# Keeping the gated product in its PSUM bank until both parts are rounded from it

### What is the reference?

```python
x1 = silu(einsum('td,eid->tei', xf, w1))      # 64 experts of 64, and a shared one of 256
x3 = einsum('td,eid->tei', xf, w3)
y  = einsum('tei,eid->ted', x1 * x3, w2)
routed = einsum('ted,te->td', y, comb)        # comb: softmax of the top 6 scores, else 0
shared = silu(xf @ w_sg.T) * (xf @ w_su.T) @ w_sd.T
return routed + shared
```

### What was edited?

The SBUF tensor `hid` is gone. DVE writes the product back over x3 in its PSUM bank; ScalarE reads the high part's input there, one pair after the product instead of two, and DVE reads the low part's input there. TensorE may start the next x3 in a bank only after the low part (`s_lo`), where it waited for the product (`s_h`). Banks, their order, and the places of the attention steps are as before.

```diff
-        hid = sb("hid", [P, HID_SLOTS, GT])
...
-                nc.scalar.activation(hid_hi[:, k, :], hid[:, k, :], ACT.Copy).then_inc(s_hi, 1)
+                nc.scalar.activation(hid_hi[:, k, :], x3_ps[:, X3_SLOT[q], 0:GT], ACT.Copy).then_inc(s_hi, 1)
...
-                after(dve, s_lo, last_use(HID_SLOT, g, q))
-                nc.vector.tensor_tensor(hid[:, HID_SLOT[q], :], x3_ps[:, X3_SLOT[q], 0:GT], factor,
-                                        ALU.mult).then_inc(s_h, 1)
+                hid = x3_ps[:, X3_SLOT[q], 0:GT]
+                nc.vector.tensor_tensor(hid, hid, factor, ALU.mult).then_inc(s_h, 1)
...
-                nc.vector.tensor_tensor(hid_lo[:, k, :], hid[:, k, :], hid_hi[:, k, :].bitcast(F32),
+                nc.vector.tensor_tensor(hid_lo[:, k, :], x3_ps[:, X3_SLOT[q], 0:GT], hid_hi[:, k, :].bitcast(F32),
                                         ALU.subtract).then_inc(s_lo, 1)
...
-                after(pe, s_h, last_use(X3_SLOT, g, q))
+                after(pe, s_lo, last_use(X3_SLOT, g, q))
...
-HI_LAG, LO_LAG = 2, 1
+HI_LAG, LO_LAG = 1, 1
```

### Where does the old version spend its time?

One profiled execution on the slowest core, in us unless ns is written; L12 is line 12 of the kernel. 1 busy time (PEld: TensorE's weight loads), 2 busy tenths in 40 slices (PEclk: granted clock), 3 DMA queues, 4 the chain that ended last, 5 costly groups with the idle time before them and its releaser, 6 DMA issues.

```text
span 1835.3 us, 30722 instructions
## 1 busy us (share of the span) xinstructions
PE 1703.0 (93%) x7808; PEld 1381.3 (75%) x7808; DVE 1557.0 (85%) x2986; ACT 845.8 (46%) x1475; POOL 1020.8 (56%) x1104
## 2 busy tenths in 40 slices
PE   5999999999579999999999999999999999999998
PEld 4888888888467777777777777777777777777777
DVE  7888788888468898889889898989889888889898
ACT  2111111111145555556656555556656555556554
POOL 6666666655045455555556555555556555555555
PEclk9999999999689999999999999999999999999999
DMA  2010000000044554454544454444544454454453
GB/s 91 27 37 27 28 27 28 27 10 9 16 102 91 119 114 101 104 119 99 118 102 107 106 121 101 112 104 100 116 105 109 101 120 97 100 122 98 112 112 84
DMA packets 104239, 157.14 MB, mean 86 GB/s; under 512 B 11060, under 2 KB 101428, under 8 KB 104216
## 3 DMA queue, kind: packets, MB, share of 16 engines
q1 hardware_dynamic: 104216, 156.87, 36.7%
HBM read 146.49 MB, written 10.32 MB: 85 GB/s over the span
## 4 chain that ended last, share of the span: by engine, by line
PE 67%; DVE 12%; issue 12%; ACT 4%; POOL 4%; DMA 1%; DVEq 1%; ACTq 0%; POOLq 0%; SPq 0%
PE u_ps L911 6%; PE u_ps L913 6%; PE u_ps L912 6%; PE x_ps L1047 5%; PE x_ps L1037 5%; PE x_ps L1038 4%; PE y_ps L1079 4%; PE x_ps L1051 4%; PE x_ps L1043 4%; PE x_ps L1044 4%; PE y_ps L1077 4%; PE y_ps L1076 4%; POOL scaled L456 3%; PE u_ps L933 3%; DVE hid L861 3%
## 5 line engine op out<-in xcount | busy, mean ns | idle before, releaser
L456 POOL TENSOR_TENSOR scaled<-sig,cbb 128x504 f32<-128x504 f32 x512 | 687.2, 1353 | 554.5 <-ACT sig L579 429.2
L867 DVE TENSOR_TENSOR hid_lo<-hid,hid_hi 128x504 fp32r<-128x504 f32 x544 | 588.6, 1082 | 103.0 <-ACT hid_hi L585 93.8
L579 ACT ACTIVATE sig<-x_ps 128x504 f32<-128x504 f32 x544 | 322.0, 592 | 394.5 <-PE x_ps L1047 291.8
L861 DVE TENSOR_TENSOR hid<-x_ps,scaled 128x504 f32<-128x504 f32 x512 | 343.5, 671 | 50.2 <-POOL scaled L456 49.7
L585 ACT ACTIVATE hid_hi<-hid 128x504 fp32r<-128x504 f32 x544 | 336.6, 619 | 44.4 <-DVE hid L861 40.5
L1037 PE MATMUL x_ps<-x_hi,w_hi 128*128 128x504 f32 x544 | 231.8, 426 | 0.0
L1079 PE MATMUL y_ps<-hid_lo,w_hi 128*128 128x504 f32 x544 | 216.6, 398 | 14.3 <-DVE hid_lo L867 14.3
L1043 PE MATMUL x_ps<-x_hi,w_hi 128*128 128x504 f32 x544 | 215.0, 395 | 8.7 <-DVE hid L861 8.7
L1047 PE MATMUL x_ps<-x_lo,w_hi 128*128 128x504 f32 x544 | 214.2, 394 | 3.2 <-DVE x_lo L848 3.2
L1044 PE MATMUL x_ps<-x_hi,w_lo 128*128 128x504 f32 x544 | 214.5, 394 | 0.0
L1038 PE MATMUL x_ps<-x_hi,w_lo 128*128 128x504 f32 x544 | 214.0, 393 | 0.0
(11 more groups left out here) (123 smaller groups left out, 2475.0 us busy)
## 6 DMA issues: line engine op xcount, KB each, us to landing
cbb<-routing_weights SPq DMA_DIRECT2D x256, 504.0 KB, 6.1
chunk<-ffw SPq DMA_DIRECT2D x16, 408.0 KB, 3.2
h_tokens<-h_sb SPq DMA_DIRECT2D x63, 64.0 KB, 1.5
h_tok<-h_tokens SPq DMA_DIRECT2D x32, 126.0 KB
out<-y_sb SPq DMA_DIRECT2D x32, 126.0 KB
ws_raw<-wt SPq DMA_DIRECT2D x4, 512.0 KB, 4.7
routing_weights<-combT SPq DMA_DIRECT2D x32, 63.0 KB, 2.1
ws_raw<-wt SPq DMA_DIRECT2D x3, 256.0 KB
```

The source lines that it names most:

```text
L456: nc.gpsimd.tensor_tensor(scaled[:, q % 2, :], sig[:, q % 2, :], cbb[:, k % 2, (q - 2) % BATCH, :], ALU.mult).then_inc(s_sc, 1)
L579: nc.scalar.activation(sig[:, q % 2, :], x1_ps[:, q % 2, 0:GT], ACT.Silu).then_inc(s_silu, 1)
L861: nc.vector.tensor_tensor(hid[:, HID_SLOT[q], :], x3_ps[:, X3_SLOT[q], 0:GT], factor, ALU.mult).then_inc(s_h, 1)
L867: nc.vector.tensor_tensor(hid_lo[:, k, :], hid[:, k, :], hid_hi[:, k, :].bitcast(F32), ALU.subtract).then_inc(s_lo, 1)
```

### How long did it take before?

| | |
|---|---|
| median of 3 runs | 1831.37 us (1828.84 to 1848.32) |
| profiled execution | 1837.15 us, span 1835.3 us |
| TensorE matmul busy | 1703.0 us (93%) |
| DVE busy | 1557.0 us (85%) |
| GpSimd busy | 1020.8 us (56%) |
| ScalarE busy | 845.8 us (46%) |
| one group, from one `y_sb` operation of DVE to the next | 1192.81 to 1277.23 us |

### Faster or slower?

The edit cost 4.3% of the run time.

The changed kernel takes 1910.92 us (median; 1908.03 to 1911.75), the kernel before 1830.8 us beside it: a ratio of 1.0427, 95% interval 1.0381 to 1.0474, 80 us more. The profiled execution spans 1906.2 us, against 1835.3 us before.

The account below looks back on a forecast made before the run. TensorE was taken to set the pace in the expert stage; new stops of 11.8 us plus 1 for restarts, against 6.7 lost today, gave 6.1 us times 16 groups, near 100 us: 1930 us, 1880 to 1975 eight times in ten.

Parts of the forecast that it names:

- The low part at PSUM's speed: On DVE, the low part no longer reads two SBUF operands: near 0.67 us instead of 1.08, about 14 us a group.
- That little of it reaches TensorE: In the expert stage, the DVE time gained lies off TensorE's path, so little of about 14 us a group reaches it.
- A slack of 0.6 us between undisturbed pairs: At the x3 banks, the low part ends after 5.6 us where three pairs take 6.2; slack was over 3 us.
- The places of the stops: TensorE waits for x3 banks at attention and routing steps and where bank 1 is reused early: 11.8 us a group.
- var1: Attention step on DVE between product and low part: TensorE stops 0.6 us a group for the held bank.
- xn1: Attention step on DVE, four xn operations taking 2.36 us: TensorE stops 1.9 us a group for the held bank.
- v: Attention step on DVE between product and low part: TensorE stops 2.0 us a group for the held bank.
- the routing steps: Three steps on DVE between product and low part: TensorE stops 2.5 us a group in all.
- bank 1 reused after two pairs: At the last pair and pair 1, bank 1 is reused after two pairs only: TensorE stops 2.3 us a group.
- Restarts: On TensorE, restarts add 1 us a group to the bank stops.
- The loss before the change: TensorE's stops in the kernel before, led by the xn stalls: 6.7 us a group, set against the new stops.
- The way to the other side: Faster low parts remove TensorE's present losses, bank waits hide in xn stalls: 1805 us; faster by over 1% given 0.07.

### Why was the prediction right, and which terms were off?

**The main cause.** The change holds each x3 bank of PSUM until DVE has made the low part from it, where the bank used to come free after the product. TensorE then stops before x3. That wait alone, added to the old kernel with its high part rounded one pair after the product, takes it from 1798.8 to 1992.8 us: 194 us. Keeping the product in PSUM gives 82 us of that back (1992.8 to 1910.9 us), because the low part that ends each wait is shorter (0.67 us on average against 0.92): the distances from x1 to x3 shrink by 4.5 us a group. The earlier high part gives 34.7 us (1833.5 to 1798.8 us). So the sum is 1833.5 - 34.7 + 194.0 - 81.9 = 1910.9 us, with the parts added in this order; another order was not run, and each difference is good to some 3 us, as the kernel before took 1830.5 to 1833.5 us beside these kernels. With the products of just the nine pairs whose banks TensorE waits for put back in SBUF, the kernel takes 1827.1 us, though the other 25 products stay in PSUM.

**What was forecast.** Slower, 1930 us with 1880 to 1975; measured 1910.9 us.

**The low part at PSUM's speed: right.** Forecast 0.67 us, measured 0.671 us on average where it had been 1.08 us, 14.0 us of DVE a group. The cause shows in the timeline of the kernel before:

```profile
1188.81 1.29 POOL L456 TENSOR_TENSOR scaled<-sig,cbb 128x504 f32<-128x504 f32 x1 [1.23 <-ACT sig L579]
1189.28 1.36 DVE L867 TENSOR_TENSOR hid_lo<-hid,hid_hi 128x504 fp32r<-128x504 f32 x1 [0.56 <-ACT hid_hi L585]
```

The low part began while GpSimd's product was running and ended 0.54 us after it; in the same kernel the 123 low parts that meet no GpSimd work take 0.66 to 0.69 us. With one input in PSUM the low part of the changed kernel is never over 0.683 us, though 405 of 544 overlap GpSimd work. The Trainium skill, "SBUF — State Buffer", section "Who interferes with whom", says that a DVE instruction with two SBUF inputs contends with a GpSimd instruction that reads SBUF, and that one with at most one SBUF input does not, outside DVE's two-port performance modes. The section "SBUF: two separate sides" of the same page of the Trainium skill says that the second to start is blocked until the first is done. The trace agrees: 1.36 us against 0.67, and an end that follows GpSimd's, by 0.54 us where a whole low part takes 0.67.

**That little of it reaches TensorE: only half right.** Once a bank is held, the low part is on TensorE's path, and its speed is worth the 82 us above. The forecast did count the fast low part in its slack and its stops, so the sum did not suffer, but its sentence on the gain put it off the path. Fast low parts also reach TensorE where no bank is waited for: with nine products back in SBUF and 25 in PSUM, x3 to the next x1 behind pair 11 is 1.73 us, where it is 2.68 with all 34 in SBUF and the same order on ScalarE.

**A slack of 0.6 us between undisturbed pairs: right.** Pairs without an attention step or a short reuse show no stop in the changed kernel, 0.69 us from x1 to x3 as before. Their product starts 2.27 us after their x3 matmul began, where 2.2 was forecast. The low part ends 0.49 to 0.59 us before the x3 matmul that needs its bank at the tightest plain pairs (4, 5, 8, 15 and 32); where TensorE is stopped, x3 starts 0.06 us after that end. Before the change the product ended 3.2 us ahead, as the forecast's "over 3". With the slow low part and the held bank one does appear, 0.78 us before pair 4.

**The places of the stops: right.** They stand at the steps named and at the short reuse; the three routing steps stop TensorE before two pairs, 27 and 28. The sizes, forecast and measured, per group (var, xn and v are DVE's variance, normalisation and value steps of the attention): var1 0.6 and 0.85 us, xn1 1.9 and 1.15, v 2.0 and 1.85, var2 0.6 and 0.81, xn2 1.9 and 1.15, the routing steps 2.5 and 1.73, bank 1 reused after two pairs 2.3 and 2.92; in all 11.8 and 10.4 (10.3 by means). Restarts were put at 1 us and measure 0.7. The xn terms were sized too large: the four xn operations were taken at the 2.36 us of the old kernel and measure 2.08 to 2.11 us; the rest of the gap would fit that TensorE was already late by the var stop two pairs before, which no run separates. The reuse after two pairs was sized 0.6 us too small; putting its two pairs back in SBUF alone gives 1868.2 us, 43 us less.

**The loss before the change: near.** Of TensorE's old stops 6.7 us a group were put down as replaced; 6.2 us went, by means: 1.8 and 2.4 where it waited for xn ahead of the transposes behind pairs 11 and 22, 1.2 where it waited for the routing weights behind pair 29, 0.5 at pair 0 for x_lo, the low part of the tokens, 0.3 behind pair 23. The forecast gave only the xn waits a source (33.9 us over 17 waits, 4.0 us a group); the other 2.7 us stood without one, and 2.0 were measured. Together, 6.1 us a group times 16 was forecast; 10.3 + 0.7 - 6.2 = 4.8 was measured, times 15, which is the 71 us between the two profiled spans. The stops were sized too large by 1.5 us, and that is the largest part of the miss.

**The step that was missing: the earlier high part.** The forecast gave it no term. Rounding the high part one pair after the product instead of two, and nothing else, makes the kernel 1.8% faster (1.5 to 2.0%), 1798.8 us. DVE had waited 103 us for high parts that stood behind a silu on ScalarE and then waits 0.7 us, but most of TensorE's gain comes another way: DVE starts the first xn step at the same place as before (4.94 and 4.96 us after x3 of pair 9). The steps take less time: the four xn operations 1.39 us in place of 2.37, and the last of the comb step 0.42 in place of 1.56. The slow ones of before nearly all began while a GpSimd operation ran and ended just after it (0.08 and 0.28 us), and with the earlier high part there are none. That is read from the two traces; no run moves these operations alone. The changed kernel contains the earlier high part, and part of the 6.2 us that went away may be its doing. How much the change would have cost with the high part two pairs after the product was not run.

**The way to the other side** was that faster low parts would remove TensorE's old losses while the bank waits hid in the xn stops. At the xn steps something like it happened: the wait for xn before the transposes is gone (3.63 to 1.83 us and 3.77 to 1.83 us behind pairs 11 and 22), and a stop of 1.15 us for the bank stands ahead of each in its place. The fast low parts are not needed for that: with the banks held and the product in SBUF both waits are gone as well (1.83 us). It could not turn the result, for only 4.2 us a group of the old loss lay at the xn steps, against 10.4 us of new stops at nine places.

### What carries over to other kernels?

Before a buffer is held one step longer, work out the slack of its ring for a plain iteration and then for every iteration with extra work in the chain, and at the place where the ring is reused early: here a slack of some 0.5 us at a plain pair was enough for 25 of 34 pairs and failed at the other nine. If only some iterations lack slack, treat those alone: the other product can stay where it is cheap. And test the side edit that a change brings along by itself: here the reordered high part alone made the kernel 34.7 us faster, and the change as a whole hid it.

### What did the runs show that was not expected?

- One place earlier in ScalarE's order for the high part gives 34.7 us (1833.5 to 1798.8 us), on an engine that is busy 46% of the time. Most of the gain goes with where DVE's attention operations fall beside GpSimd's: the same four xn operations take 2.37 us in one kernel and 1.39 us in the other.
- A faster operation on DVE (14.0 us a group) did not shorten TensorE's plain pairs at all; with the banks held it is worth 82 us.
- Writing the product over its own PSUM input takes 689 ns, against 671 ns into SBUF.
- A stop that is removed by reordering can move on by one pair: with the low part ahead of the step, 1.06 us came back before pair 18 and 1.76 us before pair 29.
